# Scatters in two bursts around the prefix sums, and the last tables in smaller parts

## What was changed

GpSimd: in each step the seven scatters fall into a burst of three and a burst of four, and between them GpSimd waits until PE's prefix sums of the same step are done (`prefix_done`). At s = 16 the power stands behind the first three scatters, and there is no wait. The scatters of the last group come in tiles 11 to 14, and the remaining second choices begin at tile 1.

VectorE: the table for the early tiles is computed one step later, in two parts. The last group's statistics, gate, choice, ranks and tables, which stood in few large pieces in tiles 1 to 5, stand in smaller ones in tiles 0 to 16, each behind that tile's `finish`. Copies of expert blocks run three tiles ahead and not two. The sync queue waits for the region ends later.

```diff
@@ -180,7 +180,7 @@
         H_BANKS, X2_BANK, AGG_BANK, QR_BANK, SM_BANK = 3, 3, 5, 6, 7
         MS, PR, TO = 0, 64, 192
 
-        LAST_GATE, LAST_RANKS = 2, 4
+        LAST_GATE, LAST_RANKS, LAST_FIRSTS = 9, 9, 11
 
         SECONDS_FROM = 3
         SECONDS_LEFT = 3 * (G + 1 - SECONDS_FROM)
@@ -352,11 +352,12 @@
                 else:
                     sp.wait_ge(slots_normed, i - 5)
                 load_slots(i)
-            sp.wait_ge(ends_ready, 1)
             for i in range(RING, EARLY):
                 load_slots(i)
-                if i - RING < KE:
-                    pad(i - RING)
+                if i == EARLY - KE:
+                    sp.wait_ge(ends_ready, 1)
+                if i >= EARLY - KE:
+                    pad(i - (EARLY - KE))
             sp.wait_ge(tables_ready, 1)
             sp.wait_ge(padded, 16 * (KE + TOP_K))
             sp.wait_ge(late_dispatched, 16 * JT * (G - EARLY_GROUPS))
@@ -447,12 +448,18 @@
             pow_ln1(3)
             pow_ln1(4)
             for s in range(1, G + 1):
-                pow_step(s)
+                if s < G:
+                    pow_step(s)
                 if live(s - 2):
                     dispatch(s - 2, 0, 0)
                     dispatch(s - 2, 1, 0)
                 if s >= SECONDS_FROM:
                     second(3 * (s - SECONDS_FROM))
+                if s == G:
+                    pow_step(s)
+                else:
+
+                    pool.wait_ge(prefix_done, s)
                 if live(s - 2):
                     dispatch(s - 2, 2, 0)
                     dispatch(s - 2, 3, 0)
@@ -461,13 +468,11 @@
                     second(3 * (s - SECONDS_FROM) + 2)
 
             for i in range(NT):
-                late = i - (LAST_RANKS + 2)
-                if late == -1:
-                    for j in range(JT):
-                        dispatch(G - 1, j, 0)
-
-                n = SECONDS_LEFT + late // 5 * 2 + (late % 5 == 2)
-                if late >= 0 and late % 5 in (0, 2) and n < G * JT:
+                if LAST_FIRSTS <= i < LAST_FIRSTS + JT:
+                    dispatch(G - 1, i - LAST_FIRSTS, 0)
+
+                n = SECONDS_LEFT + (i - 1) // 5 * 2 + (i % 5 == 3)
+                if i % 5 in (1, 3) and n < G * JT:
                     second(n)
                 if i == TILES:
 
@@ -810,19 +815,23 @@
                 dve.tensor_tensor(agg_r[:, g % 2, :], agg[:, g % 3, :], ps[:, QR_BANK, :],
                                   ALU.mult).then_inc(agg_r_ready, 1)
 
-            def second_norm(g):
+            def take_x2(g):
                 dve.wait_ge(l2_done, g + 1)
-                mine = payload[:, cols(g), :]
                 for h in range(2):
                     m = dve.tensor_tensor(
                         payload[:, g * JT + h:(g + 1) * JT:2, X2:PAY],
                         ps[:, X2_BANK + h, 0:2 * ZW].rearrange("p (j w) -> p j w", j=2),
                         b2_all[:].rearrange("p (a w) -> p a w", a=1).to_broadcast([P, 2, ZW]), ALU.add)
                     m.then_inc(x2_ready, 1)
+
+            def stats2_of(g):
                 dve.wait_ge(x2_ready, 2 * (g + 1))
                 for j in range(JT):
                     m = dve.bn_stats(stats2[:, j, :], payload[:, g * JT + j, X2:X2 + P])
                 ln2.link(m)
+
+            def moments2_of(g):
+                mine = payload[:, cols(g), :]
                 for j in range(JT):
                     m = dve.bn_aggr(payload[:, g * JT + j, MEAN:RSTD + 1], stats2[:, j, :])
                 ln2.link(m)
@@ -837,16 +846,20 @@
                 gate.link(dve.tensor_tensor(logits[:], scaled[:],
                                             bg_all[:].rearrange("p (a e) -> p a e", a=1).to_broadcast([P, JT, E]),
                                             ALU.add))
+
+            def gate_top(g):
                 for j in range(JT):
                     m = dve.max(top_vals[:, j, :], logits[:, j, :])
                 gate.link(m)
 
-            def gate_choice(g):
+            def gate_index(g):
                 for j in range(JT):
                     m = dve.max_index(top_idx[:, j, :], top_vals[:, j, :], logits[:, j, :])
+                gate.link(m)
+
+            def gate_choice(g):
                 dve.tensor_tensor(gap[:, cols(g)], top_vals[:, :, 0], top_vals[:, :, 1],
                                   ALU.subtract).then_inc(gap_ready, 1)
-                gate.link(m)
                 gate.link(dve.tensor_copy(top_no[:], top_idx[:, :, 0:TOP_K]))
                 after(dve, prefix_done, g - 1)
                 for k in range(TOP_K):
@@ -857,7 +870,7 @@
                         ALU.is_equal)
                 m.then_inc(chosen_ready, 1)
 
-            def place_rows(g):
+            def rank_rows(g):
                 dve.wait_ge(prefix_done, g + 1)
                 ranks.link(dve.tensor_tensor(
                     row_cand[:], ps[:, SM_BANK, PR:PR + JT * KE].rearrange("p (j g) -> p j g", j=JT),
@@ -866,6 +879,8 @@
                                   ALU.add).then_inc(prefix_used, 1)
                 ranks.link(dve.tensor_tensor(
                     row_cand[:], row_cand[:], chosen[:, g % 2, :].rearrange("p (j g) -> p j g", j=JT), ALU.mult))
+
+            def place_rows(g):
                 ranks.link(dve.tensor_reduce(
                     row_f[:], row_cand[:].rearrange("p j (k e) -> p (j k) e", k=TOP_K), AX.X, ALU.add))
                 dve.wait_ge(tanh_ready, g + 1)
@@ -911,7 +926,7 @@
 
             tables = Chain(dve, table_chain)
 
-            def early_table():
+            def early_table_1():
 
                 full, cum = tiles_f[:, 0:E], tiles_cum[:, 0:E]
                 dve.wait_ge(pool_consts, 5)
@@ -928,6 +943,8 @@
                 dve.tensor_copy(taken[:, 0:1], taken_cum[:, 0:1])
                 dve.tensor_tensor(taken[:, 1:E], taken_cum[:, 1:E], taken_cum[:, 0:E - 1], ALU.subtract)
                 tables.link(dve.tensor_tensor(skipped[:, 0:E], passed[:, 0:E], skip[:, 0:E], ALU.mult))
+
+            def early_table_2():
                 dve.tensor_reduce(tile_row[:, 0:1], skipped[:, 0:E], AX.X, ALU.add)
                 dve.memset(taken_step[:], 0.0)
                 dve.tensor_scalar(first_row[:, 1:2], tile_no[:], float(SLOTS), None, ALU.mult)
@@ -957,20 +974,26 @@
                                               ALU.logical_shift_right))
                 tables.link(dve.tensor_copy(tiles_f[:], tiles_i[:]))
                 tables.link(dve.tensor_tensor(tiles_f[:, 0:E], tiles_f[:, 0:E], taken[:], ALU.subtract))
+
+            def last_tables_2():
                 dve.tensor_scalar(skip[:], tiles_f[:], -float(SLOTS), float(REGION), ALU.mult, ALU.add)
                 for k in range(TOP_K):
                     ks = slice(k * E, (k + 1) * E)
                     m = dve.tensor_tensor_scan(tiles_cum[:, ks], tiles_f[:, ks], zeros_e[:], 0.0, ALU.add, ALU.add)
                 tables.link(m)
 
-            def last_tables_2():
+            def last_tables_3():
                 dve.scalar_tensor_tensor(skip[:, 0:E], taken_step[:], float(SLOTS), skip[:, 0:E], ALU.mult, ALU.add)
                 tables.link(dve.tensor_scalar(passed[:], tiles_cum[:], tile_no[:, 0:1], None, ALU.is_le))
                 dve.tensor_reduce(tile_expert[:], passed[:].rearrange("p (k e) -> p k e", k=TOP_K), AX.X, ALU.add)
+
+            def last_tables_4():
                 tables.link(dve.tensor_tensor(skipped[:], passed[:], skip[:], ALU.mult))
                 tables.link(dve.tensor_reduce(tile_row[:], skipped[:].rearrange("p (k e) -> p k e", k=TOP_K),
                                               AX.X, ALU.add))
                 dve.tensor_scalar(over[:], tile_expert[:], float(E), float(DUMMY), ALU.is_ge, ALU.mult)
+
+            def last_tables_5():
                 tables.link(dve.tensor_tensor(tile_row[:], tile_row[:], first_row[:], ALU.add))
                 tables.link(dve.tensor_tensor(tile_row[:], tile_row[:], over[:], ALU.add))
                 tables.link(dve.tensor_scalar(expert_tab[:], tile_expert[:], float(E - 1), float(BLOCK),
@@ -1014,7 +1037,9 @@
             stats1_of(4)
             for s in range(G):
                 if live(s - 1):
-                    second_norm(s - 1)
+                    take_x2(s - 1)
+                    stats2_of(s - 1)
+                    moments2_of(s - 1)
                 if s > 0 and live(s + 1):
                     mean_square(s + 1)
                 if s == 0:
@@ -1025,24 +1050,30 @@
                     place_adj(s + 4)
                 if live(s + STATS_FROM):
                     stats1_of(s + STATS_FROM)
+                if s == EARLY_GROUPS + 1:
+                    early_table_1()
                 if live(s - 1):
                     gate_scores(s - 1)
+                    gate_top(s - 1)
                 if s > 0 and live(s + 1):
                     scale_agg(s + 1)
                 if live(s - 1):
+                    gate_index(s - 1)
                     gate_choice(s - 1)
+                if s == EARLY_GROUPS + 1:
```

(46 more changed lines are left out.)

## The program it belongs to

```python
def gnn(x, adj, eps, W1, b1, rms_weight, W2, b2):
    agg = eps * x + einsum('bnm,bmd->bnd', adj, x)
    h = silu(rmsnorm(agg @ W1 + b1, rms_weight))
    return h @ W2 + b2

def ffn(x, Wg, bg, W1, b1, W2, b2):
    logits = x @ Wg + bg
    top_w, top_i = top_k(logits, 2)
    top_w = softmax(top_w)
    w_dense = sum(one_hot(top_i, 8) * top_w[..., None], axis=1)
    out = 0
    for e in range(8):
        h = gelu(x @ W1[e] + b1[e])
        out = out + w_dense[:, e:e + 1] * (h @ W2[e] + b2[e])
    return out

x = x + gnn(layernorm(x), adj, ...)
x = x + ffn(layernorm(x), ...)
```

## The kernel as it stood

| | |
|---|---|
| time, median of 3 runs | 497.71 us (495.89 to 744.64) |
| the profiled execution's own time | 495.37 us |
| its span | 493.6 us |
| PE busy | 470.4 us (95%) |
| DVE busy | 347.6 us (70%) |
| POOL busy | 351.6 us (71%) |
| ACT busy | 262.9 us (53%) |
| chain that ended last | PE 74%, POOL 15%, issue 5%, DVE 4% |
| PE's granted clock from 20 to 450 us | 1.00 |

### One profiled run, no edit

The page is one execution under the profiler, slowest core; times in us unless marked ns, Lnnn a source line. Parts: engine busy times, 40 slices in busy tenths (PEclk is TensorE's granted clock), DMA queues, the critical chain, the costliest instruction groups (busy, mean ns, idle before and its releaser), DMA issues.

```text
span 493.6 us, 14184 instructions
## 1 busy us (share of the span) xinstructions
PE 470.4 (95%) x3715; PEld 425.7 (86%) x3715; DVE 347.6 (70%) x1485; ACT 262.9 (53%) x828; POOL 351.6 (71%) x310
## 2 busy tenths in 40 slices
PE   7899999999999989878999999999999999999991
PEld 5787777888878867678999999999999999999991
DVE  5597888888877675777767777777666666666660
ACT  1133333333333332555777777777777777777770
POOL 2221588787778758777777777775588888888885
PEclk8799999999999999999999999999999999999997
DMA  6994122222222212333444432323245555555430
GB/s 190 399 279 152 55 72 74 73 71 67 63 64 67 78 30 62 84 79 101 110 114 108 108 89 81 89 69 96 43 65 71 69 71 69 75 74 72 55 34 6
DMA packets 54436, 44.78 MB, mean 91 GB/s; under 512 B 9506, under 2 KB 46024, under 8 KB 54360
## 3 DMA queue, kind: packets, MB, share of 16 engines
q1 hardware_dynamic: 36480, 26.11, 20.2%
q0 software_dynamic: 16592, 17.13, 17.4%
q10 hardware_dynamic: 1288, 0.62, 0.5%
HBM read 25.49 MB, written 19.25 MB: 91 GB/s over the span
## 4 chain that ended last, share of the span: by engine, by line
PE 74%; POOL 15%; issue 5%; DVE 4%; ACT 1%; POOLq 0%; DVEq 0%; ACTq 0%
PE ps L639 17%; PE ps L654 17%; POOL out_y L434 13%; PE ps L565 11%; PE ps L551 10%; PE ps L517 3%; PE ps L525 3%; PE ps L558 3%; PE ps L533 2%; PE ps L632 2%; PE ps L543 1%; PE ps L586 1%; POOL powers L408 1%; POOLq L71 0%; PE ps L491 0%
## 5 line engine op out<-in xcount | busy, mean ns | idle before, releaser
L741 ACT ACTIVATE gelu_t<-ps,block_w 128x128 f32<-128x128 f32 x568 | 162.1, 368 | 37.5 <-PE ps L639 37.0
L639 PE MATMUL ps<-slot_t,block_w 128*128 128x128 f32 x1136 | 150.8, 276 | 4.5 <-ACT slot_t L735 3.9
L419 POOL DMA_INDIRECT dispatched_rows<-payload,row_idx x128 | 125.6, 981 | 37.4 <-issue 34.6
L654 PE MATMUL ps<-experts,gelu_t 128*128 x1136 | 150.4, 275 | 0.6 <-ACT gelu_t L741 0.4
L639 PEld LDWEIGHTS ps<-slot_t,block_w 128*128 128x128 f32 x1136 | 138.2, 192 | 5.9 <-ACT slot_t L735 5.0
L654 PEld LDWEIGHTS ps<-experts,gelu_t 128*128 128x128 f32 x1136 | 138.2, 192 | 1.1 <-issue 1.1
L434 POOL DMA_INDIRECT out_y<-y_out,slot_rows x71 | 112.8, 1589 | 23.7 <-issue 21.0
L1050 DVE TENSOR_TENSOR y_bias<-ps,block_w 128x128 f32<-128x128 f32 x142 | 41.4, 292 | 79.4 <-PE ps L654 78.4
L431 POOL DMA_INDIRECT out_y<-y_out,slot_rows x71 | 71.1, 1002 | 26.4 <-issue 19.4
L982 DVE COPY block_w<-experts 128x644 f32 x142 | 72.2, 508 | 1.2 <-issue 1.0
L565 PE MATMUL ps<-w2e,hidden 128*128 128x136 f32 x512 | 69.6, 279 | 0.0
(11 more groups left out here) (145 smaller groups left out, 434.5 us busy)
## 6 DMA issues: line engine op xcount, KB each, us to landing
slot_rows<-dispatched_rows SPq DMA_DIRECT2D x142, 66.5 KB, 2.0
xs<-in_x SPq DMA_DIRECT2D x16, 256.0 KB, 6.9
xs_t<-in_x_t SPq DMA_DIRECT2D x16, 256.0 KB, 3.2
experts<-in_f_w SPq DMA_DIRECT2D x16, 256.0 KB, 5.1
out_y<-y_out,slot_rows POOLq DMA_INDIRECT x142, 3.3
adj_in<-in_adj_t SPq DMA_DIRECT2D x16, 128.0 KB, 4.1
dispatched_rows<-payload,row_idx POOLq DMA_INDIRECT x128, 2.4
dispatched_rows<-pad_rows SPq DMA_DIRECT2D x18, 66.5 KB
```

What stands on the lines that cost most here:

```text
L419: pool.indirect_dma_start(rows[k], bass.IndirectOffsetOnAxis(row_idx[:, g, j * TOP_K + k:j * TOP_K + k + 1], 0), payload[:, g * JT + j, 0: ...
L639: mm = pe.matmul(bank((2 * i + c // 2) % FH_BANKS, c % 2 * SLOTS, SLOTS), block_w[:, i % BLOCKS, c * P:(c + 1) * P], slot_t[:, i % 2, :], ...
L654: mm = pe.matmul(bank(Y_BANK + i % 2, 0, P), gelu_t[:, i % 2, c, :], experts[:, bass.ds(at + (OW2 + c * P), P)], start=(c == 0), stop=(c = ...
L741: act.activation(gelu_t[:, i % 2, c, :], ps[:, (2 * i + c // 2) % FH_BANKS, c % 2 * SLOTS:(c % 2 + 1) * SLOTS], ACT.Gelu, bias=block_w[:, ...
```

## Timing with the edit

Slower: a run takes 1.3% more time than it did.

The kernel takes 502.84 us (median of 10 runs, 498.13 to 508.35), the kernel before 496.21 us beside it (median of 10, 492.62 to 744.64); the ratio is 1.013, with a 95% interval of 1.0079 to 1.0181. It is slower, by a good one per cent. Every ratio and interval in this document leaves out executions that fell into a slower state, which the medians take in, so a ratio can differ from the quotient of two medians.

The account below looks back on a forecast made before the run. PE was taken to bound the steps, with GpSimd nearly full; losses of 10.6 us less gains of about 2 and 3 gave net 5.6 us on 496 to 498, so 502.5 us, between 495 and 508.

Parts of the forecast that it names:

- The stretch that decides: In each step, from prefix sums to the end of GpSimd's power: about 7.6 us, where PE's next spread had begun after 6.55.
- the gap ahead of the power: On GpSimd, between the last scatter of the second burst and the power: 0.25 us.
- the one ahead of the burst: On GpSimd, from the end of PE's prefix sums to the start of the four scatters: 0.1 to 0.35 us.
- Eight steps with a power of 12 columns: PE would wait about 1.05 us for the power in each of these eight steps, a loss of 8.4 us.
- Three steps with one of 8 columns: The power takes 1.67 us there, leaving a PE wait of about 0.4 us in each step, 1.2 us lost.
- From the last spread to the first tile: The first tiles wait for the last power of the same GpSimd queue: a loss of perhaps 1 us.
- The early table: In one step it no longer holds back the power, where PE waited 1.63 us; with other effects, about 2 us gained.
- The first tiles: PE sat idle 2.36 and 2.62 us there; with DVE's routing and tables spread over tiles, 3 of 5 us saved.
- The sum: Over the whole kernel, losses of 10.6 us less the gains: net 5.6 us slower, on a base of 496 to 498.
- The way to the other side: Strongest way to a time not slower: the power still arrives in time for PE's spread, only gains left, 492 us.

## Looking back

### Why the prediction was right

The main cause is this: GpSimd's wait for PE's prefix sums puts four scatters between the end of those sums and the power, GpSimd's one instruction per step whose result PE needs for its next spread of the norms. With the change a steady step takes 12.44 us, without the wait 11.44 us. Taken out of the change, the wait leaves 492.83 us of 502.84 us; added alone to the kernel before, it makes that kernel 1.0226 times as long, 504.24 us.

**The stretch that decides.** The prediction set what GpSimd has to do after the wait, about 7.6 us, against the 6.55 us that PE itself needs from the prefix sums to the next spread. Measured were 7.50 us: 0.28 us to the first scatter, 4.80 us of burst, 0.03 us to the power, 2.33 us of power and 0.06 us to PE. The estimate of the gap ahead of the power was too high (0.25 us; with its data ready it starts 0.03 us behind a scatter), the one ahead of the burst (0.1 to 0.35 us) held. With three scatters behind the wait the power ended 0.38 us before PE wanted it, and the kernel took 492.40 us; with five the step grew by 1.23 us more, to 13.67 us, and the kernel took 519.52 us in its one run. So up to three scatters cost nothing here, and from the fourth on PE pays for what does not fit: 1.00 us for the fourth and 1.23 us for the fifth.

**The losses term by term,** from the spreads on PE with the change and with the change without its wait. Eight steps with a power of 12 columns: 8.4 us forecast, 99.45 - 91.55 = 7.90 us measured. Three steps with one of 8 columns: 1.2 forecast, 35.25 - 34.18 = 1.07 measured. From the last spread to the first tile: 1 forecast, 16.02 - 14.63 = 1.39 measured; VectorE waits 2.71 us for the last power there and not 1.16. Together 10.36 us, where 10.6 had been summed.

**The early table.** It was to hold the power back no longer, computed in two parts a step later: 2 us forecast. From the first of these spreads to the last the kernel takes 125.73 us without the wait and 127.73 us before, 2.00 us less.

**The first tiles.** The forecast that 3 of some 5 idle us would be saved came near the net gain in the expert tiles, 275.19 - 273.07 = 2.12 us with the wait taken out, by luck: it had one gain too small and did not have a loss. Without the wait tile 34 begins 63.86 us after the first tile and not 69.55 us after it: the first tiles gained 5.69 us, nearly twice what was counted. From tile 34 to tile 44 the kernel then takes 22.52 us and not 18.96, and so gives 3.56 us back. There the sync queue, which takes 2.2 us for a load and a pad (16 pads fill the ends of the regions) where a tile takes 1.9, issues the pads beside the loads of tiles 24 to 39, and the load of tile 40 stands behind the landing of the last. With the pads four tiles earlier, and GpSimd's writes as they were in the program, the same ten tiles took 19.11 us. That kernel ran once, at 490.73 us.

**The clock.** In the profiled execution of the change itself the tiles gained nothing: 275.10 us. Tile 34 begins 64.47 us after the first, and the next ten tiles take 23.95 us. The hole there is one wait of 2.09 us and the granted clock behind it 0.70 from 296 to 300 us; without GpSimd's wait it is two waits of 1.00 and 0.76 us, and the clock from 270 to 300 us stays at 1.00. The 3.27 us of idle PE ahead of the first tile were likewise followed by a clock of 0.75, from 220 to 225 us, which cost 0.6 us. But without GpSimd's wait 2.24 us of idle PE at the same place were not followed by a lower clock, and with three scatters behind the wait an idle time of about that length was (0.63 from 206 to 210 us). What decides between the two is not shown.

**What was missed.** A third expert block is copied ahead of the first tile's rows. From the last spread to the first tile the kernel takes 13.50 us before and 14.63 us without the wait, 1.13 us more. VectorE starts the third copy 1.22 us behind the second and the first tile's rows 0.42 us behind the last copy, as it did before, and PE waits 2.24 us for those rows and not 1.11; no run left the copy out alone. So by the traces all that the change brings beside the wait is 0.87 us in the steps (2.00 - 1.13) and 2.12 us in the tiles, 3.0 us and not 5. The runs do not resolve it: without the wait the ratio to the kernel before is 0.9968, with an interval of 0.9923 to 1.0014.

**The sum** of 5.6 us was thus a little low: 10.36 - 3.0 = 7.4 us by these traces, and 6.6 us between the medians. That the forecast of 502.5 us lies only 0.3 us from 502.84 us is in part luck: the sum was 1.0 us short of the medians' difference, and the base that it was added to, 496 to 498 us, stood mostly above the 496.21 us measured. The way to the other side that the prediction named, a power that arrives in time with only the gains left, 492 us, is what one scatter less behind the wait gives: 492.40 us.

The Trainium skill, page "DMA: Bandwidth & Descriptors", section "Latency and other measured facts", gives about 1 us for the first byte of a DMA issued by GpSimd and puts it down to the cores that write the descriptors. No trace here shows the first byte; what they show is that each scatter takes 0.96 us of GpSimd's own time, which is of that size. The Trainium skill, page "Perfetto Trace Analysis", section "Optimization Strategy", says that a gap that repeats on the engine that should be full can mean too few buffers. Here the gap of 0.78 us in each step was none of that: it closed with the buffers as they were, when one scatter moved ahead of the wait.

### What to carry to other kernels

An engine that is 71% busy over the kernel can be full in a stage: before a wait is put into an in-order queue, set the work that stands behind it, up to the next result that another engine needs, against the time that engine has until then. Where the sum was under it the wait was free here (6.2 us against 6.55), and where it was over, each step paid about the difference (7.50 us against 6.55); moving one instruction ahead of the wait can be worth the whole loss (here 10 us for one scatter of 1.26 us). When small work is spread over many iterations, look too at what is moved to the end with it: a queue that is slower than the loop for some iterations needs iterations behind them to catch up.

### What the runs showed of the hardware

GpSimd's power -1/2 took 1.04, 1.67 and 2.33 us for 4, 8 and 12 columns on 128 partitions, so 0.16 us a column over 0.4 us. An indirect scatter of 128 rows of 532 bytes held GpSimd for 0.96 us with 0.30 us between two of them, and with the wait on a semaphore that PE signals, the first followed the end of PE's matmuls by 0.28 us. A pair of DMAs whose addresses come from registers, one load and one pad, took the sync queue 2.2 us. PE's granted clock was at times lower right behind a stretch of idle PE: 0.75 behind 3.27 us without work and 0.70 behind 2.09 us in the profile of the change, but 1.00 behind 2.24 us in that of the change without the wait.
